# A transformer layer in float32: GpSimd prepares a turn's weights ahead of its wait for the maxima, and the second layer norm's inverse root comes from a GpSimd power and a Newton step

### What is the reference?

```python
def layer(x):                                   # x: 2 x 1024 x 512, float32
    x = x + attn(layernorm(x))                  # 32 heads of 16, 8 KV heads, softmax, no mask
    z = layernorm(x)                            # (z - mean) / sqrt(var + 1e-5)
    gate = z @ gate_w.T + (z @ gate_a.T) @ gate_b.T    # 512 -> 1376, rank 16
    up   = z @ up_w.T   + (z @ up_a.T) @ up_b.T
    h = silu(gate) * up
    return x + h @ down_w.T + (h @ down_a.T) @ down_b.T   # 1376 -> 512
```

### What does the change do?

In every turn GpSimd places V and prepares the weight pieces before it waits for the turned maxima, where it did so behind their split; the last pieces follow at once. The square root on ScalarE and the reciprocal on VectorE of the second layer norm are replaced: GpSimd adds EPS to the variances and raises them to -0.5, and VectorE refines the result by one Newton step of three operations.

```diff
--- before.py
+++ after.py
@@ -42,7 +42,6 @@
 INVERT_STEP = 20
 O_STEP = 22
 O_PIECES = 3
-STD_STEP = 28
 T_BEHIND = 30
 T_STEP = 4
 PARTS = 4
@@ -147,6 +146,10 @@
         mv = at("mv", [P, CT, 2], F32)
         std = at("std", [P, CT], F32)
         rstd = at("rstd", [P, CT], F32)
+        rstd2 = at("rstd2", [P, CT], F32)
+        newton = at("newton", [P, CT], F32)
+        var_eps = at("var_eps", [P, CT], F32)
+        root = at("root", [P, CT], F32)
         eps = at("eps", [P, 1], F32)
         warm = at("warm", [P, 2], F32)
         sums = at("sums", [P, 8 * 2 * CHUNK // P], F32)
@@ -260,7 +263,7 @@
         s_x2st = sem("x2_stored")
         s_st2 = sem("ln2_stats")
         s_mv2 = sem("ln2_mean_var")
-        s_sd2 = sem("ln2_std")
+        s_seed2 = sem("ln2_rstd_seed")
         s_rs2 = sem("ln2_rstd")
         s_z2 = sem("ln2_normed")
         s_zh2 = sem("z2_hi")
@@ -605,16 +608,14 @@
             pool.wait_ge(s_ones1, 1)
             pool.memset(v_cur[1][:, :, :], 1.0).then_inc(s_ones1, 1)
             pool.memset(ones[:, :], 1.0).then_inc(s_ones1, 1)
-            pool.wait_ge(s_ones1, 3)
+            pool.memset(root[:, :], -0.5).then_inc(s_ones1, 1)
+            pool.wait_ge(s_ones1, 4)
 
             def split_max(i, r):
 
                 par = r % 2
                 n = 4 * i + r
-                if not isinstance(i, int) or n > 0:
-                    pool.wait_ge(s_wadd, n)
-                if not isinstance(i, int) or n > 1:
-                    pool.wait_ge(s_wh, n - 1)
+                if n > 1:
                     pool.wait_ge(s_mrow[par], 16 * 2 * SPLIT * (2 * i + r // 2))
                 pool.wait_ge(s_mrows, n + 1)
                 pool.tensor_tensor(mrows[par][0][:, :], mturned[:, :], ones[:, :], ALU.mult).then_inc(s_mhi, 1)
@@ -650,32 +651,39 @@
 
 
                 n = 4 * i + r
+                if n >= 1:
+                    pool.wait_ge(s_wadd, n)
+                if n >= 2:
+                    pool.wait_ge(s_wh, n - 1)
                 add_lora(n, r % 2, 16 * (2 * i + r // 2 + 1))
-                if not isinstance(i, int) or n >= 1:
+                if n >= 1:
                     high_weights(n - 1)
-                if not isinstance(i, int) or n >= 2:
+                if n >= 2:
                     low_weights(n - 2)
 
             def turn(i):
                 for r in range(4):
-                    split_max(i, r)
-                    if isinstance(i, int) and i == 0 and r == 0:
+                    first = i == 0 and r == 0
+                    if first:
+                        split_max(i, r)
                         pool.wait_ge(s_vev, CHUNKS)
                         pool.wait_ge(s_lev[0], LORA_KEPT[0])
                         pool.wait_ge(s_lev[1], LORA_KEPT[1])
                     if r % 2 == 0:
                         place_v(i, r // 2)
                     prepare_pieces(i, r)
-
-            turn(0)
-            for i in range(1, TURNS):
+                    if 4 * i + r == PAIRS - 1:
+                        pool.wait_ge(s_wadd, PAIRS)
+                        high_weights(PAIRS - 1)
+                        pool.wait_ge(s_wh, PAIRS - 1)
+                        low_weights(PAIRS - 2)
+                        pool.wait_ge(s_wh, PAIRS)
+                        low_weights(PAIRS - 1)
+                    if not first:
+                        split_max(i, r)
+
+            for i in range(TURNS):
                 turn(i)
-            pool.wait_ge(s_wadd, PAIRS)
-            high_weights(PAIRS - 1)
-            pool.wait_ge(s_wh, PAIRS - 1)
-            low_weights(PAIRS - 2)
-            pool.wait_ge(s_wh, PAIRS)
-            low_weights(PAIRS - 1)
 
 
             def norm_o(c):
@@ -685,8 +693,17 @@
                     pool.wait_ge(s_oh, DT * c + kk + 1)
                     pool.tensor_tensor(ol[:, kk, :], o_in[:, kk, :], oh[:, kk, :], ALU.subtract).then_inc(s_ol, 1)
 
+            def seed_of(c):
+
+                pool.wait_ge(s_mv2, CT * (c + 1))
+                pool.tensor_scalar(var_eps[:, :], mv[:, :, 1], EPS, None, ALU.add).then_inc(s_seed2, 1)
+                pool.wait_ge(s_seed2, 2 * c + 1)
+                pool.tensor_tensor(rstd2[:, :], var_eps[:, :], root[:, :], ALU.pow).then_inc(s_seed2, 1)
+
+            seed_of(0)
             for c in range(1, CHUNKS):
                 norm_o(c)
+                seed_of(c)
 
 
         @block.scalar
@@ -803,8 +820,6 @@
                 if r == TURN - 1:
                     turned(0, 0, 2, -2)
                 step(TURNS - 1, r)
-                if r == STD_STEP:
-                    std_of(0, s_sd2, s_mv2)
 
 
             def high_o(c, kk):
@@ -834,8 +849,6 @@
                         gate(c, n, at_k, i)
                         if not last and 1 <= n <= DT:
                             high_o(c + 1, n - 1)
-                        if not last and n == 9:
-                            std_of(c + 1, s_sd2, s_mv2)
                     if what == "T":
                         turned(c + 1, n, at_k, i)
                     k += 1
@@ -990,11 +1003,22 @@
                 for j in (2 * part, 2 * part + 1):
                     v.bn_aggr(mv[:, j, :], stats[:, j, :]).then_inc(s_mv2, 1)
 
+            def refine_rstd(c):
+                v.wait_ge(s_seed2, 2 * c + 2)
+                v.tensor_tensor(newton[:, :], var_eps[:, :], rstd2[:, :], ALU.mult).then_inc(s_rs2, 1)
+                v.wait_ge(s_rs2, 3 * c + 1)
+                v.scalar_tensor_tensor(newton[:, :], newton[:, :], -0.5, rstd2[:, :], ALU.mult, ALU.mult)\
+                    .then_inc(s_rs2, 1)
+                v.wait_ge(s_rs2, 3 * c + 2)
+                v.scalar_tensor_tensor(rstd2[:, :], newton[:, :], 1.5, rstd2[:, :], ALU.add, ALU.mult)\
+                    .then_inc(s_rs2, 1)
+                v.wait_ge(s_rs2, 3 * c + 3)
+
             def norm2(c):
-                rstd_of(c, s_sd2, s_rs2)
+                refine_rstd(c)
                 v.wait_ge(s_x2st, 16 * (c + 1))
                 for j in range(CT):
-                    v.tensor_scalar(xz[:, j, :], xz[:, j, :], mv[:, j, 0:1], rstd[:, j:j + 1],
+                    v.tensor_scalar(xz[:, j, :], xz[:, j, :], mv[:, j, 0:1], rstd2[:, j:j + 1],
                                     ALU.subtract, ALU.mult).then_inc(s_z2, 1)
 
             def low_turned(c, part, i):
```

### Where does the old version spend its time?

The page is one execution under the profiler, slowest core; times in us unless marked ns, Lnnn a source line. Parts: engine busy times, 40 slices in busy tenths (PEclk is TensorE's granted clock), DMA queues, the critical chain, the costliest instruction groups (busy, mean ns, idle before and its releaser), DMA issues.

```text
span 1278.1 us, 16783 instructions
## 1 busy us (share of the span) xinstructions
PE 1215.3 (95%) x6499; PEld 695.6 (54%) x6499; DVE 792.4 (62%) x821; ACT 681.7 (53%) x1296; POOL 206.1 (16%) x220
## 2 busy tenths in 40 slices
PE   6599999999999999999999999889999999999998
PEld 5586533333333333333333333337888888888886
DVE  5746589898988898888888988522123123113212
ACT  2122578888888888888888888353103203212111
POOL 4900012121211112121212121201100300300000
PEclk9798699999999999999999999789999999999999
DMA  9354002121212121212121211214003102200200
GB/s 203 122 193 141 23 30 70 45 61 43 73 43 65 39 73 43 71 34 72 43 73 32 72 43 44 91 43 142 1 34 125 40 34 63 103 1 33 66 1 33
DMA packets 44622, 81.85 MB, mean 64 GB/s; under 512 B 10624, under 2 KB 12672, under 8 KB 43904
## 3 DMA queue, kind: packets, MB, share of 16 engines
q1 hardware_dynamic: 44544, 80.79, 19.9%
HBM read 52.71 MB, written 27.53 MB: 63 GB/s over the span
## 4 chain that ended last, share of the span: by engine, by line
PE 81%; ACT 10%; DVE 4%; issue 3%; DMA 2%; SPq 0%; DVEq 0%; ACTq 0%
PE psum L1219 20%; PE psum L1205 19%; PE psum L1074 12%; PE psum L1076 12%; PE psum L1075 12%; ACT probs L773 9%; PE psum L1106 3%; DMA q_parts<-qp 1%; DVE z L872 1%; PE psum L1144 1%; PE psum L1276 1%; DMA w_raw<-w_q 1%; PE psum L1121 1%; DVE o_in L967 1%; DVE negmax L889 0%
## 5 line engine op out<-in xcount | busy, mean ns | idle before, releaser
L889 DVE TENSOR_REDUCE negmax<-psum 128x1 f32<-128x1024 f32 x500 | 587.0, 1219 | 78.0 <-PE psum L1106 77.9
L773 ACT ACTIVATE probs<-psum 128x512 f32<-128x512 f32 x1024 | 532.1, 604 | 132.3 <-PE psum L1205 129.1
L1205 PE MATMUL psum<-qaug,kaug 50*128 50x512 f32 x1024 | 382.8, 452 | 28.4 <-ACT probs L773 14.9
L1106 PE MATMUL psum<-kaug,qaug 48*128 48x512 f32 x1024 | 401.4, 470 | 0.5 <-DVE negmax L889 0.5
L1205 PEld LDWEIGHTS psum<-qaug,kaug 50*128 50x128 f32 x1024 | 171.3, 186 | 320.2 <-ACT probs L773 256.6
L1219 PE MATMUL psum<-probs,v_cur 128*32 128x512 f32 x2048 | 277.1, 614 | 0.0
L1106 PEld LDWEIGHTS psum<-kaug,qaug 48*128 48x128 f32 x1024 | 168.3, 187 | 30.1 <-DVE negmax L889 13.4
L1013 DVE TENSOR_TENSOR act<-psum,act 128x512 f32<-128x512 f32 (+1 forms) x44 | 30.4, 691 | 237.7 <-ACT act L821 237.7
L821 ACT ACTIVATE act<-psum 128x512 f32<-128x512 f32 (+1 forms) x44 | 26.3, 598 | 275.1 <-PE psum L1076 275.1
L1074 PE MATMUL psum<-z2h,w_hi 128*128 128x512 f32 (+1 forms) x352 | 139.1, 395 | 1.7 <-DVE z2l L1040 1.7
L1076 PE MATMUL psum<-z2l,w_hi 128*128 128x512 f32 (+1 forms) x352 | 138.9, 395 | 0.0
(11 more groups left out here) (96 smaller groups left out, 1003.4 us busy)
## 6 DMA issues: line engine op xcount, KB each, us to landing
qaug<-q_parts SPq DMA_DIRECT2D x192, 64.0 KB, 2.2
stage<-w_ffn SPq DMA_DIRECT2D x32, 260.0 KB, 2.7
q_parts<-qp SPq DMA_DIRECT2D x16, 512.0 KB, 2.8
o_sums<-o_raw SPq DMA_DIRECT2D x32, 256.0 KB, 2.1
kaug<-k_parts SPq DMA_DIRECT2D x96, 64.0 KB, 2.2
xin<-x SPq DMA_DIRECT2D x16, 256.0 KB, 3.9
o_in<-o_sums SPq DMA_DIRECT2D x16, 256.0 KB
den<-inverted_sums SPq DMA_DIRECT2D x16, 256.0 KB
```

The costliest lines, as they stand in the source:

```text
L773: a.activation(probs[(r % 2) * 4 + s][:, :], bank[score_bank(r, s)], ACT.Exp, scale=SCALE)\
L889: v.tensor_reduce(negmax[pair % 2][:, col:col + 1], maxslot[q], AX_X, ALU.max, negate=True).then_inc(s_mred, 1)
L1106: ins = pe.matmul(maxslot[q][:, half * 512:(half + 1) * 512], qaug[pair % 4][rows, qt * P:(qt + 1) * P], kaug[pair // 2 % 2][rows, half * ...
L1205: pe.matmul(bank[score_bank(r, s)], kaug[pair // 2 % 2][rows, kt * P:(kt + 1) * P], qaug[pair % 4][rows, half * CHUNK:(half + 1) * CHUNK], ...
```

### What were the times without the change?

| what | value |
|---|---|
| runs | 1274.11, 1267.84, 1273.43 us; median 1273.43 |
| profiled execution | 1279.94 us, span 1278.1 us, mean granted clock 0.969 |
| busy | PE 1215.3 us (95%), DVE 792.4 (62%), ACT 681.7 (53%), POOL 206.1 (16%) |
| last chain | PE 81%, ACT 10%, DVE 4%, issue 3% |
| VectorE's four products of O for chunk 0 (L967) | 0.63, 0.68, 7.06, 0.69 us |
| a weight piece on GpSimd | add 1.29, high part 0.61, low part 1.29 us |
| GpSimd idle ahead of each split of the maxima | about 17 us |
| granted clock at 812:824, 824:830, 830:836, 836:848 | 0.58, 0.50, 0.93, 1.00 |
| granted clock at 851:854, 854:857, 857:860, 860:866, 866:871 | 1.00, 0.63, 0.50, 0.58, 1.00 |
| first row of transposes of z2 | 861.69 |
| VectorE's second norm of chunk 0 (L997) | starts at 853.33, 1.92 us |
| DMA in 848:851 and 851:854 (the store of x2, 1.05 MB) | 218 and 131 GB/s |

### Faster or slower?

The edit saved 0.73% of the run time.

The changed kernel took 1262.09 us, the median of 16 runs (1251.58 to 1266.11), beside 1272.42 us (1260.38 to 1285.02) for the kernel before: a ratio of 0.9927, 95% interval 0.9902 to 0.9952. By the ratio that is 9.3 us less, with 6.1 to 12.5 us inside the interval, where 17 us were forecast. Ratio and interval leave out runs over 1.5% above the fastest of their kernel, here two of before (1283.08 and 1285.02 us) and none of after; the medians are of all runs, and they are 10.3 us apart.

A forecast was written before the change was run, and what follows sets the result against it. TensorE was taken to set the time through most of the kernel. Two stalls late in attention, 11 + 7 = 18 us of 1273.4 us, gave a forecast of 1256 us, range 1250 to 1265 us.

The forecast's parts named there:

- first stall: Last eleven attention steps: a VectorE product of O took 7.06 us beside GpSimd's weight pieces; removal gives about 11 us.
- second stall: Last eleven attention steps: the square root's two table loads make TensorE wait 2.83 us, then half clock; about 7 us back.
- the power is hidden: Second layer norm: a GpSimd power of up to about 2 us is hidden behind the store of x2.
- the reordering in the other turns gives nothing: Attention's other turns: doing the weight pieces earlier gains nothing, since GpSimd is idle 17 us before each split.
- The stated rival: Second layer norm: GpSimd's power needs some ten microseconds, transposes wait at half clock, 1282 us; slower was given 0.02.

### Why was the prediction right in its causes and too large in its sum?

**What the gain is.** Two stalls at the end of attention are gone. With GpSimd's order changed alone the kernel took 1265.24 us (ratio 0.9938, 0.9907 to 0.9968); with the root moved alone 1269.03 us (0.9971, 0.9935 to 1.0008); with both 1262.1 us (0.9927, 0.9902 to 0.9952). The reductions of the single ratios add up to 0.91%, beside 0.73% for both, which is inside the intervals.

**The first stall was read rightly, and it is the larger part.** The prediction said that one VectorE product of O took 7.06 us instead of 0.68 because GpSimd's weight pieces ran beside it. It is shown by two opposite moves: with the pieces 20 us ahead, and with the same last pieces held back until VectorE had split O, the product took 0.94 us, TensorE's 4.3 us wait was gone, and the times were 1265.24 and 1264.05 us against 1272. In the traces with the stall GpSimd's six operations follow each other without a pause for 6.1 us, and VectorE's one ends 0.56 us after the last of them. It had started 0.2 to 0.4 us ahead of the six, while GpSimd still split the maxima. The Trainium skill, "SBUF — State Buffer", section "SBUF: two separate sides", states that a VectorE operation with two SBUF inputs and a GpSimd operation that reads SBUF compete for one shared pair of ports, that the one which starts first has it for its whole instruction, and that the other is fully blocked. The traces agree that VectorE is blocked, and show more: it was held through six instructions, not one.

**The term for it was mis-sized.** The prediction set 11 us for this stall: 4.3 us of TensorE's wait, and 6.9 us for 15.4 us at a granted clock of 0.50 behind it (the lower of the two levels, 1.2 GHz), of which it counted 45%, since a PV step took 1.94 us there and 1.07 us at the full clock. All of it came from one trace. The table has the four profiled executions of before. The half clock is twice (1 - granted clock) times the length, over windows of 6 us, and only what lies behind the wait. The measured cost is the part that holds this stall, from ScalarE's copy of the last turned maxima to its copy of the last but one O (24.7, 25.7, 28.9 and 29.9 us), less the 18.7 us that it took in both traces after.

| execution of before | TensorE's wait | half clock behind it | wait + 45% of that | measured cost |
|---|---|---|---|---|
| 1266.24 us | 4.30 us | 3.7 us | 6.0 us | 6.0 us |
| 1269.62 us | 4.30 us | 5.9 us | 7.0 us | 6.9 us |
| 1277.55 us | 4.28 us | 13.3 us | 10.3 us | 10.1 us |
| 1279.94 us | 4.29 us | 15.6 us | 11.3 us | 11.2 us |

So the way in which the term was priced holds in every execution. What failed is the length of the half clock: the wait repeats and the half clock doesn't. In the kernel with the root moved alone it lasted 27 us, in an execution of 1276.85 us. The cost is 8.6 us on average, and the trace that the prediction used was the dearest of the four, 6.5 us above the median of 1273.4 us from which the sum was taken. Why the half clock lasts longer in one execution than in another stays open.

**The second stall was right, in cause and nearly in size.** Two table loads of 1.28 us and 0.30 us of square root between exponentials made TensorE wait 2.8 us and then run at half clock; 7 us were set for it. The part that holds it (from ScalarE's copy of the last but one O to the first gate matmul) took 35.4, 34.7, 33.9 and 35.4 us before and 28.7 us after: 5.1 to 6.6 us, 6.1 us on average. The Trainium skill, "ScalarE: Activation LUTs", section "What ACT_TABLE_LOAD costs", states about 1283 ns for the load, which these traces have, and about 1380 ns of drain for each switch. They don't show the drain: root and exponential start 0.01 us after their load ends, and ScalarE's gap was 2.9 us for both switches.

**That the power is hidden was right.** It took 1.04 us, with sum and Newton steps 1.95 us, and the norm then waited 0.25 us for the store of x2. In the feed-forward chunks neither the lost table loads nor the new operations changed TensorE's time: 104.07 us a chunk at equal addresses, with the old root and with the new.

**What the prediction left out.** The four new small tiles move every tile behind them by 128 bytes in a partition, and a feed-forward chunk then takes 104.69 us instead of 104.07 us, 2.1 us in all from the first gate matmul to the end (409.6 against 407.5 us). The kernel before with 128 bytes left free there, and no other edit, has 104.69 us; the changed kernel with the old addresses has 104.07 us and 407.6 us. The root moved alone brings the new tiles too: 6.1 us for the table loads, less 2.1 us for the addresses, is 4.0 us, beside the 3.7 us measured (from 8.3 us less to 1.0 us more in the interval).

**The sum by what was measured.** 8.6 + 6.1 - 2.1 us is 12.6 us, against the forecast's 17, and 9.3 us measured by the ratio with 6.1 to 12.5 us in its interval. Much of the distance is in how the runs are averaged, because the executions of before scatter with the length of the half clock. The medians of all runs are 10.3 us apart, their means 11.1 us, and the means of all runs on record of the two kernels (1272.7 us in 91, 1260.3 us in 26) are 12.4 us apart, with an estimated standard error of 1.2 us from their scatter. So the sum and the times agree within the noise. Two things stay open. In two of the four executions of before a last dip of the clock cost about 1.5 us in the first feed-forward chunk; it is in none of the traces after, but in none of the four other traces that keep one or both of the stalls either, so it isn't shown that the change removes it. And ahead of GpSimd's second split of the maxima executions of one kernel differ by up to 8 us (161.2 to 169.3 us before, 164.6 and 167.9 us after), so nothing is put down to the change there.

**That the reordering in the other turns gives nothing held.** From GpSimd's second split of the maxima to its last it took 636.0 to 636.5 us in the four traces of before, 636.1 and 636.2 us after.

The stated rival, a GpSimd power of some ten microseconds, did not come about.

### What carries over to other kernels?

Look at the longest instance of an operation, not at its mean: one VectorE operation with two SBUF inputs that takes ten times its usual time beside an unbroken run of GpSimd work is a stall, and holding the GpSimd work back by one wait cures it as well as moving it ahead. Price a clock dip behind a stall from several executions, since in one and the same kernel the wait was 4.3 us each time while the half clock behind it lasted from 3.7 to 15.6 us; and take the gain off the time of the execution that it was read from, not off the median. A new small tile shifts all tiles behind it: put it into padding or at the end, and compare the pace of unchanged matmuls.

### What did the runs show of the hardware that was not expected?

- VectorE's operation gets no turn between back-to-back GpSimd instructions: in all six traces with the pieces beside it, it took 6.9 to 7.1 us. It hit the operation that VectorE had started 0.2 to 0.4 us before the first piece: the third product of O in four traces, the split behind the second product in the two with moved addresses.
- A shift of 128 bytes made the mean record of a matmul with 128 columns of weights and 512 streamed columns longer by up to 6 ns of 389 ns, when its weights came from a shifted tile and the other side from one that had not shifted: 104.69 against 104.07 us, 0.6% of a stage that is all TensorE.
- After equal waits of 4.3 us at nearly equal places the granted clock of 0.50 lasted from 3.7 to 15.6 us, in four executions of one kernel. With both stalls gone the clock stayed at 1.00 from 800 us on in all three traces, through the end of attention.
- GpSimd's power of 128x4 elements took 1.04 us, where its addition of a constant over 128x4 elements took 0.23 us.
